# Reordering the drain of an attention and adapter kernel: banks for the last four heads, and who computes batch 6's first feed-forward add

**Profiler page.** How to read it: one execution, slowest core, us unless ns; L and a number is a source line. 1 busy time by engine, 2 the same in 40 slices (tenths; PEclk the granted TensorE clock), 3 DMA queues, 4 the chain that set the end, 5 groups by cost and what they waited for, 6 DMA issues and landing times.

```text
span 253.8 us, 5823 instructions
## 1 busy us (share of the span) xinstructions
PE 226.6 (89%) x1820; PEld 168.9 (67%) x1820; DVE 209.4 (83%) x904; ACT 191.2 (75%) x412; POOL 87.9 (35%) x116
## 2 busy tenths in 40 slices
PE   0599697989798899999999999999999989998991
PEld 0487465756475677777777867786778667866871
DVE  6588786999769998699688997799778997864996
ACT  8579576987478669986799788978897768678580
POOL 6427032560308903530335033503350530010672
PEclk9999899999799999999999999999999999999998
DMA  4893679994893479567933797479646910000004
GB/s 128 307 385 126 190 228 302 383 364 130 245 392 130 137 241 367 207 190 249 388 120 103 217 346 280 126 236 354 233 124 198 380 68 0 0 4 1 0 30 138
DMA packets 32355, 51.06 MB, mean 201 GB/s; under 512 B 2811, under 2 KB 14492, under 8 KB 31317
## 3 DMA queue, kind: packets, MB, share of 16 engines
q1 hardware_dynamic: 32036, 50.63, 59.4%
q10 hardware_dynamic: 288, 0.07, 0.1%
HBM read 45.41 MB, written 5.28 MB: 200 GB/s over the span
## 4 chain that ended last, share of the span: by engine, by line
PE 57%; DVE 21%; DMA 8%; issue 6%; SPq 4%; ACT 2%; POOL 1%; DVEq 0%; ACTq 0%; POOLq 0%
PE bank L1003 17%; PE bank L1091 10%; PE bank L1057 7%; PE bank L1050 6%; DVE F L824 6%; PE bank L1146 5%; PE bank L1161 3%; DMA F<-in_fside 3%; DVE F L836 3%; DMA kparts_dram<-parts 3%; SPq L304 2%; SPq L312 2%; PE bank L1171 1%; DVE u L897 1%; PE bank L1125 1%
## 5 line engine op out<-in xcount | busy, mean ns | idle before, releaser
L824 DVE CUSTOM_DVE_ANT_0 F<-bank,F 128x256 f32<-128x256 f32 x256 | 96.8, 419 | 26.4 <-PE bank L1057 22.9
L558 ACT ACTIVATE PT<-bank 128x512 f32<-128x512 f32 x128 | 73.2, 589 | 19.4 <-PE bank L1003 18.6
L1003 PE MATMUL bank<-idf,F 128*128 128x128 f32 x512 | 77.9, 275 | 0.7 <-ACT PT L558 0.7
L568 ACT ACTIVATE F<-F,mx 128x256 f32<-128x256 f32 x128 | 57.8, 503 | 11.1 <-DVE mx L824 10.9
L1003 PEld LDWEIGHTS bank<-idf,F 128*128 128x128 f32 x512 | 60.4, 141 | 4.6 <-issue 2.4
L1050 PE MATMUL bank<-maskb,idb 128*128 128x512 bf16 x96 | 37.8, 394 | 10.0 <-DVE mx L824 4.9
L1057 PE MATMUL bank<-kstack,qstack 120*128 120x256 bf16 x240 | 46.7, 276 | 0.0
L836 DVE TENSOR_SCALAR F<-F,mx 128x256 f32<-128x256 f32 x128 | 46.7, 406 | 0.0
L377 POOL TENSOR_TENSOR F<-F,maskb 128x512 f32<-128x512 f32 x32 | 37.9, 1194 | 4.8 <-DMA F<-in_fside 3.9
L385 POOL TENSOR_SCALAR rstd<-mv 128x2 f32<-128x2 f32 (+2 forms) x18 | 4.1, 227 | 101.2 <-DVE mv L882 84.7
L1091 PE MATMUL bank<-PT,vaug 128*32 128x256 f32 x512 | 34.9, 391 | 0.5 <-ACT PT L558 0.5
(11 more groups left out here) (139 smaller groups left out, 308.9 us busy)
## 6 DMA issues: line engine op xcount, KB each, us to landing
F<-in_fside SPq DMA_DIRECT2D x32, 1024.0 KB, 10.6
kstack<-kparts_dram SPq DMA_DIRECT2D x21, 192.0 KB
qstack<-qparts_dram SPq DMA_DIRECT2D x21, 192.0 KB
kparts_dram<-parts SPq DMA_DIRECT2D x7, 192.0 KB, 2.1
qparts_dram<-parts SPq DMA_DIRECT2D x7, 192.0 KB, 2.3
x_sb<-in_x SPq DMA_DIRECT2D x8, 128.0 KB, 8.7
kparts_dram<-parts SPq DMA_DIRECT2D x7, 128.0 KB, 2.1
out<-x_sb SPq DMA_DIRECT2D x3, 256.0 KB, 2.2
```

What stands on the lines that cost most here:

```text
L558: nc.scalar.activation(PT[:, k % NPT, :, :], ZB[k % 2][:, :].rearrange("p (t q) -> p t q", t=QT), ACT.Exp, scale=(-1.0 if center_engine(h) ...
L568: last = nc.scalar.activation(z, z, ACT.Identity, bias=mx[:, n % 2, t, place(h):place(h) + 1], scale=-1.0)
L824: last = nc.vector.tensor_tensor_reduce(out=F[:, r, h % G, t, :], in0=SB[h % 2][:, t * S:(t + 1) * S], in1=F[:, r, h % G, t, :], scale=1.0 ...
L1003: return mm(dst, src, idf[:, :], start=start, stop=stop, is_transpose=True)
```

**Old kernel.**

- time, median of 3 runs: 258.35 us (256.08 to 259.01)
- time of the profiled execution: 255.55 us
- span of the profiled execution: 253.8 us
- granted TensorE clock, mean: 0.982
- TensorE busy: 226.6 us (89%)
- VectorE busy: 209.4 us (83%)
- ScalarE busy: 191.2 us (75%)
- GpSimd busy: 87.9 us (35%)
- last 14 us of the span (240 to 254): TensorE, VectorE, ScalarE busy: 8.10, 11.22, 6.18 us

**Reference program.**

```python
x = _ln(src) * (1.0 + scale) + shift
scores = einsum('bhqd,bhkd->bhqk', q / sqrt(HEAD_DIM), k) + attention_bias
probs = softmax(where(src_mask, -inf, scores))
x = x + (einsum('bhqk,bhkd->bhqd', probs, v) merged @ Wo + bo)
h = _ln(x) * g2 + beta2
u = h @ W1 + b1
x = x + (u * sigmoid(1.702 * u)) @ W2 + b2
hidden = gelu(x @ down_W.T + down_b)                 # 32 wide
hidden = hidden @ expert_W[idx].T + expert_b[idx] + domain_emb[idx]
out = _ln(hidden @ up_W.T + up_b + x) * ln_gamma + ln_beta
```

**Change tried.** The last four heads of batch 7 are all centered by VectorE and turned into four different banks: the two score banks, then the two banks for turned scores. The last two products of probabilities and values come after the four turns. Batch 6's first feed-forward product writes to banks of its own (`CB` and `SB[1]`), and its bias add `u` is computed by ScalarE in four instructions in place of two by VectorE. The gelu of batch 0 runs before the context of batch 7 is copied, and those of batches 1 to 5 are one instruction. For batches 6 and 7 the gelu takes the bias and reads the bank. VectorE's list has the statistics of group 2 after batch 7's gates, and the last step of group 2 (`norm3_beta`, 2) near the end. GpSimd scales and shifts group 0 before the reciprocal root of group 2.

```diff
 
         CENTER_ENGINE = ('vec', 'act', 'vec', 'act')
 
-        def center_engine(h):
-
-            return CENTER_ENGINE[h % len(CENTER_ENGINE)]
+        def center_engine(k):
+
+            return 'vec' if k >= B * H - G else CENTER_ENGINE[k % len(CENTER_ENGINE)]
 
         def centered_by(k):
 
-            period = len(CENTER_ENGINE)
             by = center_engine(k)
-            each = CENTER_ENGINE.count(by)
-            return sm[by + "_centered"], k // period * each + CENTER_ENGINE[:k % period + 1].count(by)
+            return sm[by + "_centered"], sum(center_engine(i) == by for i in range(k + 1))
+
+        def turned_bank(k):
+
+            return (SB if H * B - G <= k < H * B - 2 else ZB)[k % 2]
+
+        def ff1_bank(c, j):
+
+            return (CB, SB[1])[j] if c == B - 2 else (MB, MC)[j]
 
         @block.sync
         def _(sp):
...
             rstd2_out(B - 1)
             rstd3_out(0)
             rstd3_out(1)
+            gamma_beta(0)
             rstd3_out(2)
-            gamma_beta(0)
             rstd3_out(3)
             rstd3_out(4)
 
...
                 act.wait_ge(sm["turned"], k + 1)
                 if k >= NPT:
                     act.wait_ge(sm["ctx_done"], (k - NPT) // G + 1)
-                nc.scalar.activation(PT[:, k % NPT, :, :], ZB[k % 2][:, :].rearrange("p (t q) -> p t q", t=QT),
-                                     ACT.Exp, scale=(-1.0 if center_engine(h) == "act" else 1.0)
+                nc.scalar.activation(PT[:, k % NPT, :, :], turned_bank(k)[:, :].rearrange("p (t q) -> p t q", t=QT),
+                                     ACT.Exp, scale=(-1.0 if center_engine(k) == "act" else 1.0)
                                      ).then_inc(sm["probs_ready"], 1)
 
             def center(n, h):
...
                 nc.scalar.activation(hid[0:A, c, :], ff_bank(c)[0:A, S:2 * S], ACT.Identity, bias=col(DOWNB, 1, A)
                                      ).then_inc(sm["hid_ready"], 1)
 
-            def gelu(b):
-
-                act.wait_ge(sm["hid_ready"], b + 1)
-                nc.scalar.activation(hid[0:A, b, :], hid[0:A, b, :], ACT.Gelu).then_inc(sm["ghid_ready"], 1)
+            def gelu(b0, b1):
+
+                act.wait_ge(sm["hid_ready"], b1)
+                nc.scalar.activation(hid[0:A, b0:b1, :], hid[0:A, b0:b1, :], ACT.Gelu
+                                     ).then_inc(sm["ghid_ready"], b1 - b0)
+
+            def hid_gelu(c):
+
+                act.wait_ge(sm["dn_done"], c + 1)
+                nc.scalar.activation(hid[0:A, c, :], ff_bank(c)[0:A, S:2 * S], ACT.Gelu, bias=col(DOWNB, 1, A)
+                                     ).then_inc(sm["ghid_ready"], 1)
+
+            def u_by_act(c, j):
+
+                act.wait_ge(sm["ff1_done"], 2 * c + j + 1)
+                act.wait_ge(sm["ff2_done"], c)
+                for i in range(2):
+                    f = 2 * j + i
+                    last = nc.scalar.activation(ff_tiles(c)[0][:, f, :], ff1_bank(c, j)[:, i * S:(i + 1) * S],
+                                                ACT.Identity, bias=col(B1 + f))
+                last.then_inc(sm["u_ready"], 1)
 
             def wsel_store(n):
 
...
 
             y2, z = B - 2, B - 1
             drain = {(2, 3): [(wsel_store, 0)], (3, 3): [(wsel_load, 0)], (3, 15): [(adapter_out, 0), (adapter_out, 1)],
-                     (B, 3): [(hT_out, y2)],
-                     (B, 5): [(gelu, 0), (th_out, y2, 0), (gelu, 1), (ctxT_out, z), (th_out, y2, 1), (gelu, 2),
-                              (x2_out, z), (gelu, 3), (gelu, 4), (gelu, 5), (hT_out, z), (norm3_out, 0),
-                              (th_out, z, 0), (th_out, z, 1), (norm3_out, 1), (x3_out, y2), (x3_out, z),
-                              (hid_out, y2), (gelu, y2), (hid_out, z), (gelu, z)]}
+                     (B, 3): [(gelu, 0, 1)],
+                     (B, 5): [(hT_out, y2), (gelu, 1, y2), (ctxT_out, z), (u_by_act, y2, 0), (x2_out, z),
+                              (th_out, y2, 0), (u_by_act, y2, 1), (th_out, y2, 1), (hT_out, z), (norm3_out, 0),
+                              (th_out, z, 0), (th_out, z, 1), (x3_out, y2), (norm3_out, 1), (x3_out, z),
+                              (hid_gelu, y2), (hid_gelu, z)]}
             mask_bias(0)
             x1T_out(0)
             qk_exact_out(0, 1)
...
             for n in STEPS:
                 for h in range(H):
                     c, at = item((H * n + h - 1) // H, 0), (h - 1) % H
-                    if c is not None and center_engine(at) == "act":
+                    if c is not None and center_engine(H * c + at) == "act":
                         center(c, at)
                     t = turning(n, h)
                     if t is not None:
...
                      (0, 9): [(stats1, 2 * QT, 3 * QT)], (1, 15): [(wsel_out, 0)],
                      (2, 0): [(wsel_bias_out, 0)], (1, 3): [(stats1, 3 * QT, 4 * QT)], (1, 14): [(stats1, 4 * QT, 5 * QT)],
                      (2, 1): [(halve_w2, 0)], (2, 3): [(stats1, 5 * QT, B * QT)],
-                     (B, 0): [(norm2, y2), (u_out, y2, 0), (norm_ctx, z), (u_out, y2, 1), (g_out, y2, 0),
-                              (g_out, y2, 1), (stats2, z), (norm3_stats, 0), (norm2, z), (norm3_stats, 1),
-                              (norm3_stats, 2), (u_out, z, 0), (u_out, z, 1), (g_out, z, 0), (g_out, z, 1),
-                              (norm3_gamma, 2), (norm3_beta, 2), (scale_shift, 1), (norm3_stats, 3),
-                              (norm3_gamma, 3), (norm3_stats, 4), (norm3_gamma, 4), (norm3_beta, 3),
-                              (norm3_beta, 4)]}
+                     (B, 0): [(norm2, y2), (norm_ctx, z), (norm3_stats, 0), (stats2, z), (g_out, y2, 0),
+                              (norm2, z), (g_out, y2, 1), (norm3_stats, 1), (u_out, z, 0), (u_out, z, 1),
+                              (g_out, z, 0), (g_out, z, 1), (norm3_stats, 2), (norm3_gamma, 2),
+                              (scale_shift, 1), (norm3_stats, 3), (norm3_gamma, 3), (norm3_stats, 4),
+                              (norm3_gamma, 4), (norm3_beta, 2), (norm3_beta, 3), (norm3_beta, 4)]}
             for n in STEPS:
                 for h in range(H):
                     c = item(n, 0)
                     if c is not None:
                         scores(c, h)
-                        if h >= 1 and center_engine(h - 1) == "vec":
+                        if h >= 1 and center_engine(H * c + h - 1) == "vec":
                             center(c, h - 1)
-                        if h == H - 1 and center_engine(h) == "vec":
+                        if h == H - 1 and center_engine(H * c + h) == "vec":
                             center(c, h)
                     for f, back in table.get(h, []) if n < B else []:
                         c = item(n, back)
...
             def turn_scores(c, h):
 
                 k = H * c + h
-                bank = ZB[k % 2]
+                bank = turned_bank(k)
                 pe.wait_ge(*centered_by(k))
-                if k >= 2:
+                if k >= H * B - 2:
+                    pe.wait_ge(sm["probs_ready"], k - 3)
+                elif k >= H * B - G:
+                    pe.wait_ge(sm["scores_read"], k + 3)
+                elif k >= 2:
                     pe.wait_ge(sm["probs_ready"], k - 1)
                 r = (c * NG + h // G) % RING
                 for kt in range(QT):
...
             def turn_ctxn(c):
                 pe.wait_ge(sm["ctxn_ready"], c + 1)
                 if c == B - 1:
-                    pe.wait_ge(sm["u_ready"], 2 * c - 1)
+                    pe.wait_ge(sm["hT_ready"], c)
                 for t in range(QT):
                     last = turn(MB[:, t * P:(t + 1) * P], ctxn[:, t, :])
                 last.then_inc(sm["tc2_done"], 1)
...
 
                 pe.wait_ge(sm["ctxT_ready"], c + 1)
                 pe.wait_ge(sm["x1bT_ready"], c + 1)
-                if c == B - 1:
-                    pe.wait_ge(sm["u_ready"], 2 * c)
                 for t in range(QT):
                     o = MC[:, t * D:(t + 1) * D]
                     mm(o, ctxT[:, t * P:(t + 1) * P], WO, start=True, stop=False)
...
                     pe.wait_ge(sm["x2_ready"], c + 1)
                 for i in range(2):
                     f = 2 * j + i
-                    last = mm((MB, MC)[j][:, i * S:(i + 1) * S], W1[:, f * P:(f + 1) * P], hT[:, :],
+                    last = mm(ff1_bank(c, j)[:, i * S:(i + 1) * S], W1[:, f * P:(f + 1) * P], hT[:, :],
                               start=True, stop=True)
                 last.then_inc(sm["ff1_done"], 1)
 
...
             y2, z = B - 2, B - 1
             drain = {(0, 0): [(turn_z1, 1)], (0, 1): [(project_qk, 1)], (1, 14): [(expert_weights, 0)], (2, 0): [(expert_bias, 0)],
                      (3, 14): [(adapter_weights, 0), (adapter_weights, 1)],
-                     (B, 3): [(turn_z2, y2)],
-                     (B, 5): [(ff1, y2, 0), (turn_ctx, z), (ff1, y2, 1), (turn_ctxn, z), (up_project, 0),
```

(8 more changed lines are left out.)

**Estimate beforehand.** It took roughly the last 28 us as a single dependency chain shared by TensorE and VectorE, with VectorE setting the end. Its terms were said to sum to about -0.4 us, from 258.35 to 257.9 us; range 255.9 to 259.7 us.

**After the run.** The kernel now needs 1.9% more time.

The change made the kernel slower. The changed kernel took 262.32 us (median of 4 runs, 259.86 to 263.77), the kernel before 257.22 us on the same chip (254.75 to 259.01). The ratio is 1.019, 95% interval 1.010 to 1.028.

The account below looks back on a forecast made before the run.

Parts of the forecast that it names:

- the shift of batches 4 and 5: VectorE, moved almost to the end: 1.20 us for four operations instead of 2.19 us, GpSimd being idle then.
- The late stores: At the very end: the moved shift's store and the one queued behind it start late, costing 0.3 us.
- The moved statistics and shift: VectorE's gapless end: statistics of about 1.2 us come after batch 7's gates, the cheaper shift almost at the end.
- The head: Batch 7's last heads and normalisation: 0.3 us plus 0.5 us saved, most lost again, 0.3 us kept.
- The gelu with the bias folded in: Ahead of the last up-projection: folding the bias into the gelu removes a 0.47 us pass.
- The strongest way to end slower: At the end: late stores crowd the last one, VectorE slips by the moved shift, 1.2 us plus 0.8 us, giving 260.3 us.

**Why the prediction was wrong.**

The forecast was 257.9 us, within 1% of the kernel before. The changed kernel took 262.32 us against 257.22 us, a ratio of 1.019 (1.010 to 1.028).

**The cause.** The new order of the last layer norms (VectorE's, GpSimd's and TensorE's lists at the very end) costs 2.8 us. Put alone on the kernel before, it lengthened the stretch from the last score product to the end (the drain) from 29.4 to 32.2 us, as the whole change did (32.2 us, and 32.1 us in a second trace). With that order taken back, the rest of the change left 29.7 us. The final norms work on groups of batches: group 0 is batches 0 and 1, group 1 is 2 and 3, group 2 is 4 and 5. A gate is one of the two VectorE operations per batch that multiply `u` by the tanh plus one, ahead of the second feed-forward product. The loss has three parts:

| part | us | by |
|---|---|---|
| GpSimd's scale and shift of group 0 run against batch 7's gates | 1.0 | with those two operations cut to 8 elements per partition the drain is 31.2 us, and the gates take 1.47 us instead of 3.34 us |
| the shift of group 2 comes after nearly everything else on VectorE | 1.0 | read from that same run against the kernel before: VectorE ends 28.2 us after the last score product, not 27.2 us |
| the store of group 1 is held back behind that of group 2 | 0.8 | with the stores in the order of the groups the drain is 31.4 us |

The first and third were isolated by a run each, with one trace each; the second is read from traces and is also what remains of the 2.8 us. The gates themselves lost 1.9 us, but freeing them gave back only 1.0 us, because VectorE then waited 0.20 us for ScalarE and 0.61 us for the up-projection of batch 6.

**Where the argument failed: the contention moved, and the sum followed only one end of it.** The prediction said that the shift of batches 4 and 5 would cost 1.20 us instead of 2.19 us at its new place, "as GpSimd is then idle". That came true: it and the four like operations behind it took 2.18 us for eight. But GpSimd's two operations, of 1.27 us each where nothing holds them, still had to run. The change puts them ahead of GpSimd's reciprocal root of group 2, and so beside batch 7's gates. The gates read two operands from SBUF, as the shift does, and went from 1.47 to 3.34 us. They also feed the last feed-forward product, whose second half waited 0.48 us. With this swap on GpSimd alone on the kernel before, the gates took 2.96 us, the shift 1.14 us, and the drain grew by 1.0 us. The prediction had both halves in its hands, the slow shift beside GpSimd and GpSimd's new order, and had no term for the gates.

The Trainium skill states the mechanism in "SBUF — State Buffer", section "Who interferes with whom": "A DVE instruction with two SBUF inputs contends with a GpSimd instruction that reads SBUF", and it calls the ports that the two engines share an exclusive lock. The traces agree: each of the two gates ended 0.54 us after the GpSimd operation beside it, and a free gate took 0.68 to 0.69 us. VectorE's scaling by gamma, which reads one operand from PSUM, took 0.28 us per operation (1.12 us for four) in the kernel before while GpSimd's scaling ran, and the same (1.13 us) in the changed kernel beside no GpSimd operation of that size.

**The late stores: right in kind, too small.** They were put at 0.3 us; the order of the stores alone was worth 0.8 us.

**The moved statistics and shift: right in size, wrong in effect.** Statistics of about 1.2 us were forecast to move behind the gates, and 0.88 us and 0.36 us of operations did. The prediction also saw that VectorE is busy without a gap from there on. It then booked the cheaper shift of group 2 as a gain of 1.0 us. But with the gates freed, VectorE began batch 6's statistics 23.4 us after the last score product, as in the kernel before, so nothing was gained at the place that the shift had left; and at its new place, behind which little remains to be done, all of its 1.0 us counts. (The prediction's terms as it lists them add up to about -0.3 us, not -0.4 us; this decides nothing.)

**The head: the early gain was there and vanished.** Expected were 0.8 us at batch 7's normalisation, of which 0.3 us would stay. Batch 7's rows after the attention came 0.43 us earlier. Of that, 0.35 us went when GpSimd's small addition ahead of the reciprocal root took 0.57 us instead of 0.22 us, while batch 6's gate now ran: the same contention, the other way round. With everything but the new order of the last norms, the drain was 29.7 us against 29.4 us, so nothing stayed.

**The gelu with the bias folded in** did remove a pass of 0.47 us on ScalarE. What it is worth was not isolated. With the order of the last norms alone, without the fold, VectorE waited 0.30 us for batch 6's up-projection, which it did not with the fold; but its gates were 0.38 us shorter there, and the drain was 32.2 us as well.

**The strongest way to end slower**, 260.3 us by late stores (0.8 us) and the moved shift (1.2 us), named two of the three causes, near their measured sizes, and missed the gates. The measured median lies beyond it and above the range, in part by chance: of the 5.1 us between the medians the drain explains 2.8 us. The rest is put down to the stretch ahead of the last score product, which issues the same instructions in both kernels and took 223.1 to 229.8 us over eight traces of these kernels and their variants; what makes it vary was not found.

**What to carry to other kernels.**

When work is moved on an idle engine, list what it will then run beside, and ask which of those operations read two operands from SBUF: a slow operation in the old profile that becomes fast in the new order can mean that something else will pay. In a stretch where one engine is busy to the end, an added operation counts in full, but one taken out gives back only what the other engines allow: here 1.9 us taken out of the gates gave back 1.0 us. What is moved to the last place counts together with the store behind it. When a change acts on the last tenth of a kernel, compare from a mark just ahead of it, since the variation of the first nine tenths can be larger than the change: here up to 6.7 us against 2.8 us.

**What the runs showed of the hardware.**

- A blocked VectorE operation did not show up as idle. Two gates read as 3.34 us of busy time instead of 1.47 us, with no wait named, while GpSimd ran 1.27 us and 1.59 us beside them.
- The block works both ways, and a small operation waits too: a GpSimd addition of 128x2 elements took 0.57 us beside a VectorE gate of 0.66 us, and 0.22 us without one.
- With group 1's 256 KB store (batches 2 and 3) issued only behind that of group 2 (batches 4 and 5), the span ended 3.1 us after VectorE's last operation; with it issued earlier, 2.1 to 2.3 us.
